# Norm, projection and flip in the logits' PSUM banks, and a row's maximum, shift and base on VectorE

## The edit

Norm, projection and flip leave the ring of `ps_tp` for fixed places in `ps_lg`, with semaphores of their own (`side_full`, `side_out`). PE waits until the last tile taken in has left `ps_lg` before it writes them, and waits for ACT's copies of them before the next logits. The logits of half 0 of the first tile move from chunk 8 to 9, flip from 9 to 8. The negated maximum (`top_of`), and shift and base (`origin`), move from ACT to VectorE. POOL runs `moments` before `scale` and the second `second_parts`.

```diff
+        SIDE = {"norm": ps_lg[:, 0, 0:512], "out": ps_lg[:, 0, 512:CH], "flip": ps_lg[:, 1, 0:512]}
...
-            if g >= 3 and n == 1 and s == 9:
+            if g >= 3 and n == 1 and s == 8:
                 yield ("flip", G - 3, 0)
...
                     for key in between(n_, g_, s_):
-                        ring[key] = len(ring)
+                        book = side if key[0] in SIDE else ring
+                        book[key] = len(book)
+                side_upto[n_, g_] = len(side)
...
                     shortfall(n, there[1])
+                    if g >= 0 and g + 2 < NP:
+                        moments(G + 2)
                     if n and g >= 2:
                         scale(g - 2, spread_1, scale_1)
                     if n:
                         second_parts(there[1])
-                    if g >= 0 and g + 2 < NP:
-                        moments(G + 2)
...
             def exps(T):
-                act.wait_ge(lg_copied, 2 * T + 2)
-                sc.activation(nmx0[:, one], mx[:, k, 0:1], ACT.Identity, scale=-1.0)
-                sc.activation(rise[:, one], mx[:, k, 0:1], ACT.Relu, bias=mx[:, k, 1:2], scale=-1.0)
-                sc.drain()
-                sc.activation(nmax[:, one], rise[:, one], ACT.Identity, bias=nmx0[:, one], scale=-1.0)
-                sc.drain()
+                act.wait_ge(nmax_ready, T + 1)
                 sc.activation(exps_of(T), exps_of(T), ACT.Exp, bias=nmax[:, one], scale=1.0,
                               accum_out=zrow[:, one]).then_inc(ex_done, 1)
-                act.wait_ge(poly_ready, T // 2 + 1)
-                sc.activation(shift[:, one], nmax[:, one], ACT.Identity, bias=nmean[:, one], scale=-1.0)
-                sc.drain()
-                sc.activation(base[:, one], shift[:, one], ACT.Identity, bias=poly[:, k, 0:1], scale=-1.0)
 
             def guess(n, T):
...
                 sc.activation(lnz[:, one], zrow[:, one], ACT.Ln, scale=1.0 / N)
+                act.wait_ge(base_ready, T + 1)
                 sc.drain()
...
+            def top_of(T):
+                k = T % 4
+                v.drain()
+                v.tensor_scalar(nmax[:, k:k + 1], mx[:, k, 0:1], mx[:, k, 1:2], -1.0, ALU.max, ALU.mult
+                                ).then_inc(nmax_ready, 1)
+
+            def origin(T):
+                k = T % 4
+                dve.wait_ge(poly_ready, T // 2 + 1)
+                v.tensor_tensor(shift[:, k:k + 1], nmean[:, k:k + 1], nmax[:, k:k + 1], ALU.subtract)
+                v.drain()
+                v.tensor_tensor(base[:, k:k + 1], poly[:, k, 0:1], shift[:, k:k + 1], ALU.subtract
+                                ).then_inc(base_ready, 1)
...
                             take_in(there[0], 1)
+                            top_of(there[0])
                         nearest(here[0])
+                        if new:
+                            origin(there[0])
...
                             take_in(there[1], 1)
+                            top_of(there[1])
...
                     nearest(here[1])
+                    if new:
+                        origin(there[1])
...
             def logits(n, g, j, half):
+                if j == 0 and half == 0 and (n or g >= 4):
+                    pe.wait_ge(side_out, side_upto[n, g - 2] if g >= 2 else side_upto[0, NP + 1])
...
+            def side_bank(what, G, n, g):
+                pe.wait_ge(lg_copied, 2 * tile_no(n, min(g + 1, NP - 1), 1) + 2)
+                if (what, G - 1, 0) in side:
+                    pe.wait_ge(side_out, side[what, G - 1, 0] + 1)
+                return SIDE[what]
...
             def norm(G):
-                bank = free_bank(ring["norm", G, 0])
+                bank = side_bank("norm", G, n, f + 2)
...
-                        if g + 2 < NP and s == 8:
+                        if g + 2 < NP and s == 9:
                             logits(n, g + 2, 0, 0)
```

More of the change, by code:

```diff
@@ L108, in gnn_block @@
         mx = sb("mx", [P, 4, 2])
-        nmx0 = sb("nmx0", [P, 4])
-        rise = sb("rise", [P, 4])
         nmax = sb("nmax", [P, 4])
@@ L208, in gnn_block @@
         lg_copied = sem("lg_copied")
+        nmax_ready = sem("nmax_ready")
+        base_ready = sem("base_ready")
         ex_done = sem("ex_done")
@@ L225, in gnn_block @@
         at_used = sem("at_used")
+        side_full = sem("side_full")
+        side_out = sem("side_out")
         sum_full = sem("sum_full")
@@ L296, in chunk @@
             return (tile_no(n, i // 16, i % 16 // 8), i % 8) if 0 <= i < 16 * NP else None
-        ring = {}
+        ring, side, side_upto = {}, {}, {}
+        SIDE = {"norm": ps_lg[:, 0, 0:512], "out": ps_lg[:, 0, 512:CH], "flip": ps_lg[:, 1, 0:512]}
         def between(n, g, s):
@@ L363, in store_z @@
             def store_z(G):
-                sp.wait_ge(tp_out, ring["out", G, 0] + 1)
+                sp.wait_ge(side_out, side["out", G, 0] + 1)
                 sp.dma_start(z_dram[G // NP, G % NP].rearrange("p j d -> p j d"), z_out[:]).then_inc(z_store, 16)
@@ L476, in _ @@
             sp.wait_ge(x2_store, 16 * NP)
-            sp.wait_ge(tp_full, ring["norm", 2 * NP - 1, 0] + 1)
+            sp.wait_ge(side_full, side["norm", 2 * NP - 1, 0] + 1)
             def load_x2(t):
@@ L667, in _ @@
                     pl.memset(xf_nat[:, :, D:D1], 1.0).then_inc(xf_ones, 1)
-                    pool.wait_ge(tp_full, ring["norm", NP - 2, 0] + 1)
+                    pool.wait_ge(side_full, side["norm", NP - 2, 0] + 1)
                     pool.wait_ge(xf_store, 16 * (NP - 1))
@@ L859, in sums_out @@
                 if G and j == 0:
-                    act.wait_ge(tp_full, ring["norm", G - 1, 0] + 1)
+                    act.wait_ge(side_full, side["norm", G - 1, 0] + 1)
                 if G and n == 0:
@@ L873, in norm_out @@
             def norm_out(G):
-                use = ring["norm", G, 0]
-                act.wait_ge(tp_full, use + 1)
-                sc.copy(xn_t[:], ps_tp[:, use % 2, :]).then_inc(tp_out, 1)
+                act.wait_ge(side_full, side["norm", G, 0] + 1)
+                sc.copy(xn_t[:], SIDE["norm"]).then_inc(side_out, 1)
             def project_out(G):
                 n, f = G // NP, G % NP
-                use = ring["out", G, 0]
-                bank = ps_tp[:, use % 2, :]
-                act.wait_ge(tp_full, use + 1)
+                bank = SIDE["out"]
+                act.wait_ge(side_full, side["out", G, 0] + 1)
                 if G:
@@ L892, in project_out @@
                     ins = sc.copy(t1_sb[off], bank[off, 256:512])
-                ins.then_inc(tp_out, 1)
+                ins.then_inc(side_out, 1)
             def flip_out(G):
-                use = ring["flip", G, 0]
-                act.wait_ge(tp_full, use + 1)
-                sc.copy(xn_t[:, 0:256], ps_tp[:, use % 2, 0:256]).then_inc(tp_out, 1)
+                act.wait_ge(side_full, side["flip", G, 0] + 1)
+                sc.copy(xn_t[:, 0:256], SIDE["flip"][:, 0:256]).then_inc(side_out, 1)
             def wh_out(G):
@@ L1073, in k_sums @@
                 else:
-                    dve.wait_ge(tp_out, ring["out", NP - 1, 0] + 1)
+                    dve.wait_ge(side_out, side["out", NP - 1, 0] + 1)
                 v.tensor_reduce(form[:, D:D1], k_part[:, n, :], AX.X, ALU.add).then_inc(ks_ready, 1)
@@ L1084, in take_in @@
                     dve.wait_ge(sum_full, NT)
-                    dve.wait_ge(tp_full, ring["out", NP - 1, 0] + 1)
+                    dve.wait_ge(side_full, side["out", NP - 1, 0] + 1)
                 dve.wait_ge(lg_full, 2 * T + half + 1)
@@ L1307, in norm_1 @@
             def norm_1(f):
-                dve.wait_ge(tp_out, ring["out", NP + f, 0] + 1)
+                dve.wait_ge(side_out, side["out", NP + f, 0] + 1)
                 dve.wait_ge(zx_load, 32 * (f + 1))
@@ L1337, in _ @@
                 take_in(first[0], 1)
+                top_of(first[0])
                 squares(NP * n)
@@ L1340, in _ @@
                 take_in(first[1], 1)
+                top_of(first[1])
+                for T in first:
+                    origin(T)
                 squares(NP * n + 1)
@@ L1593, in norm @@
                     mm = t_.transpose(bank[:, P * k:P * k + P], src, ident[:])
-                mm.then_inc(tp_full, 1)
+                mm.then_inc(side_full, 1)
             def project(G):
                 n, f = G // NP, G % NP
-                bank = free_bank(ring["out", G, 0])
-                pe.wait_ge(tp_out, ring["norm", G, 0] + 1)
+                bank = side_bank("out", G, n, f + 2)
+                pe.wait_ge(side_out, side["norm", G, 0] + 1)
                 for j in range(2):
@@ L1607, in project @@
                     mm = t_.matmul(bank[:, 256:512], w13_of(f), xn_t[:, 0:256], start=True, stop=True)
-                mm.then_inc(tp_full, 1)
+                mm.then_inc(side_full, 1)
             def flip(G):
-                bank = free_bank(ring["flip", G, 0])
+                bank = side_bank("flip", G, 1, G % NP + 3)
```

(6 more changed lines are left out.)

## The computation

```python
h = jnp.maximum(_layernorm(x), 0.0)
# first block, two steps n = 0, 1, with N = 4096, d = 128
q = Xa @ W1.T @ W2.T;  k = Xa @ W3.T
probs = softmax(q @ k.T)                       # (4096, 4096)
keep the largest of each row until their sum reaches 0.9, renormalise -> A
Xf = R @ Xf;  Xa = A @ Xa                      # R: row-normalised adj + I
Z = Z + Xf @ U1[n].T + Xa @ U2[n].T
x = x + layernorm(h + Z) * ln_g + ln_b
# second block: graph attention over adj
h = jnp.maximum(_layernorm(x), 0.0)
x = x + softmax(where(adj, leaky_relu(e_src + e_dst), -inf)) @ (h @ W)
```

## The kernel as it stood

| | before |
|---|---|
| time, median of 3 | 2550.38 us (2548.71 to 2552.89) |
| profiled execution, its time | 2553.14 us |
| its span | 2551.3 us |
| granted TensorE clock, mean | 0.911 of full |
| busy: PE, PEld | 2041.6 us (80%), 1788.0 us (70%) |
| busy: DVE, ACT, POOL | 2050.3 us (80%), 1852.5 us (73%), 772.4 us (30%) |

### Its profile

How to read it: one execution, slowest core, us unless ns; L and a number is a source line. 1 busy time by engine, 2 the same in 40 slices (tenths; PEclk the granted TensorE clock), 3 DMA queues, 4 the chain that set the end, 5 groups by cost and what they waited for, 6 DMA issues and landing times.

```text
span 2551.3 us, 44283 instructions
## 1 busy us (share of the span) xinstructions
PE 2041.6 (80%) x15407; PEld 1788.0 (70%) x15407; DVE 2050.3 (80%) x3882; ACT 1852.5 (73%) x2915; POOL 772.4 (30%) x1545
## 2 busy tenths in 40 slices
PE   6389999999899993487887786868488882899898
PEld 3168877888787891276776676767377881888888
DVE  4798888888888803988798888888988744999996
ACT  3978888788877637999877797878389621666665
POOL 3243233232433202433444343423244301111110
PEclk9689999999999996699988898989799895999999
DMA  3012222222222341022333332332133336455451
GB/s 95 4 53 91 95 93 90 83 95 92 86 91 89 101 134 27 4 87 75 74 58 77 73 82 59 68 86 62 35 79 83 104 79 202 178 196 186 176 198 57
DMA packets 77104, 235.89 MB, mean 92 GB/s; under 512 B 11424, under 2 KB 56352, under 8 KB 56352
## 3 DMA queue, kind: packets, MB, share of 16 engines
q1 hardware_dynamic: 76080, 232.50, 30.5%
q10 hardware_dynamic: 752, 0.16, 0.0%
HBM read 220.30 MB, written 12.34 MB: 91 GB/s over the span
## 4 chain that ended last, share of the span: by engine, by line
PE 33%; DVE 23%; ACT 18%; issue 11%; DVEq 9%; ACTq 3%; DMA 2%; SPq 0%; POOL 0%; POOLq 0%
PE ps_lg L1506 5%; PE ps_tp L1550 4%; PE ps_r L1560 4%; PE ps_r L1575 4%; PE ps_a L1575 4%; ACT unread L782 4%; PE ps_a L1560 4%; ACT e_ring L749 3%; DVE cand L1172 3%; DVEq L1418 3%; DVE e_ring L1408 3%; DVE w_buf L1165 3%; DVE e_ring L1087 3%; DVEq L1234 2%; PE ps_r L1710 2%
## 5 line engine op out<-in xcount | busy, mean ns | idle before, releaser
L854 ACT COPY at_ring<-ps_tp 128x512 f32<-128x512 f32 x512 | 288.8, 579 | 296.2 <-PE ps_tp L1550 291.7
L1506 PE MATMUL ps_lg<-k_t,q_cur 64*128 64x512 f32 x1024 | 291.5, 693 | 195.4 <-DVE e_ring L1087 188.9
L782 ACT ACTIVATE unread<-e_ring,minus,rate 128x4096 uint8<-128x4096 f32 x108 | 410.6, 3802 | 4.6
L1550 PE MATMUL ps_tp<-ident,e_ring 128*128 128x128 f32 x1728 | 280.8, 288 | 114.4 <-ACT at_ring L854 114.1
L1087 DVE TENSOR_SCALAR_CACHE_REDUCE e_ring<-ps_lg 128x2048 f32<-128x2048 f32 x108 | 247.5, 2292 | 122.5 <-PE ps_lg L1506 118.3
L1172 DVE MAX8 cand<-w_buf 128x8 f32<-128x256 f32 x1024 | 340.1, 411 | 0.1
L1550 PEld LDWEIGHTS ps_tp<-ident,e_ring 128*128 128x128 f32 x1728 | 207.4, 147 | 184.3 <-ACT at_ring L854 137.3
L573 POOL TENSOR_SCALAR tgt<-zrow 128x1 f32<-128x1 f32 x64 | 128.5, 2008 | 609.4 <-ACT e_ring L749 487.2
L1506 PEld LDWEIGHTS ps_lg<-k_t,q_cur 64*128 64x128 f32 x1024 | 98.4, 206 | 299.0 <-DVE e_ring L1087 194.4
L1165 DVE SCALAR_TENSOR_TENSOR w_buf<-e_ring,hi 128x4096 f32<-128x4096 f32 x54 | 242.2, 4485 | 68.5 <-ACT hi L845 60.4
L1291 DVE SCALAR_TENSOR_TENSOR e_ring<-e_ring,vst 128x4096 f32<-128x4096 f32 x43 | 191.3, 4482 | 20.7 <-issue 20.7
(11 more groups left out here) (363 smaller groups left out, 4897.1 us busy)
## 6 DMA issues: line engine op xcount, KB each, us to landing
adj_ring<-in_adjt SPq DMA_DIRECT2D x128, 1024.0 KB, 5.1
e_ring<-in_adj SPq DMA_DIRECT2D x16, 2048.0 KB, 7.9
adj_ring<-in_adj SPq DMA_DIRECT2D x16, 2048.0 KB, 7.6
q_cur<-q_scratch SPq DMA_DIRECT2D x64, 64.0 KB, 2.5
e_ring<-in_x SPq DMA_DIRECT2D x4, 512.0 KB, 6.8
z_scratch<-z_out SPq DMA_DIRECT2D x16, 128.0 KB, 1.8
k_t<-z_scratch SPq DMA_DIRECT2D x16, 128.0 KB, 2.1
k_t<-in_x SPq DMA_DIRECT2D x16, 128.0 KB, 2.3
```

Source lines behind the costliest of these rows:

```text
L782: sc.activation(unread[:], exps_of(T), (ACT.Relu, ACT.Sign)[kind], bias=minus1[:], scale=rate[:, k:k + 1], accum_out=sums[:, k, kind:kind ...
L854: sc.copy(at_ring[:, i % 4, :], ps_tp[:, use % 2, :]).then_inc(tp_out, 1)
L1506: mm = t_.matmul(ps_lg[:, u, 512 * c:512 * c + 512], q_cur[rows, g % 2, P * j:P * j + P], k_t[rows, col:col + 512], start=True, stop=True)
L1550: mm = t_.transpose(bank[:, P * i:P * i + P], exps_of(T)[:, P * blk:P * blk + P], ident[:])
```

## A guess before measuring

The first stage was taken as bound by a chain through ACT and PE (PE busy 92.64 of 100 us), the second by VectorE (91.46 of 100). 2550.4 - 21 + 8 gave about 2537 us, range 2514 to 2562.

## Timing with the edit

New time over old: 0.9852, so faster.

| | before | after |
|---|---|---|
| time, median of four | 2549.74 us | 2512.01 us (2511.43 to 2512.65) |
| ratio of the times | | 0.9852, 95% interval 0.9839 to 0.9865 |
| span of the profiled execution | 2551.3 us | 2509.8 us |
| busy: PE, PEld | 2041.6, 1788.0 us | 2014.0, 1759.6 us |
| busy: DVE, ACT, POOL | 2050.3, 1852.5, 772.4 us | 2078.4, 1777.8, 824.6 us |

The time fell by 37.7 us; a fall of 13 us had been forecast, and 2512.01 us lies just under the range of 2514 to 2562. To see where, the traces are cut at the first instruction of `border_value`, which VectorE executes once a step. From the first of these to the fifteenth is the first stage's run, from the seventeenth to the last the second's; the stretch between is the change of stage.

The account below looks back on a forecast made before the run.

Parts of the forecast that it names:

- First stage, forecast 21 us less: First attention stage, to about 930 us: 1.5 us saved in each of 14 steps, about 21 us less.
- the 1.5 us of the forecast: First stage, per step: 0.7 us for negated maximum, 0.4 for shift and base, perhaps 0.4 from the side banks.
- not 1.1: First stage, ACT's piece of the chain: first tile's five small instructions leave ACT, 0.7 us plus 0.4 us a step.
- forecast as 0.4: First stage: side banks let PE do the projection before ACT has copied the next turn, perhaps 0.4 us a step.
- some 7 us a step: First stage: PE's idle time, some 7 us a step, taken as the cap on the saving.
- Second stage, forecast 8 us more: Second attention stage, led by VectorE: 13 us of added instructions against some 5 us back, net about 8 us more.
- some 5 us: Second stage: VectorE waited 14.5 us on ACT's bound hi; some 5 us would come back.
- ACT's relief per step, forecast at 2.8 us: Second stage: ACT loses 2.8 us of work a step, set against VectorE's wait on hi.
- VectorE's cost, forecast 13 us more: Second stage: three small instructions more a tile on VectorE, 1.3 us a step over ten steps, 13 us more.
- at most 0.75: Second stage: three added VectorE instructions a tile, each 0.169 us plus 0.08 us of waiting, at most 0.75 us.
- The way to slower: Second stage: earlier moments delays hi, PE waits at logits; 3 us in 13 steps, about 2565 us; slower overall 0.24.

## Review

### Why the prediction was wrong

**Main cause.** The kernel gained 37.7 us because ACT no longer executes five small instructions per tile on its way to the exponentials, the guess and the bound hi: with those five executed on ACT again into spare tiles, and all else of the change kept, the time went from 2512.0 to 2554.7 us. Relieving ACT this way and leaving norm, projection and flip where they were took 2524.3 us; moving one group of logits by one chunk on top of that took 2510.5 us, as much as the whole change. So the places in `ps_lg` were not needed for the gain. With those places and the moved logits, but the five instructions left on ACT, the kernel took 2542.5 us where the kernel before took 2550.0.

**First stage, forecast 21 us less, measured 21.6 less.** The total was met, in part by luck. Where the granted clock was 1.00, a step took 51.8 us before and 50.3 after, the 1.5 us of the forecast. But relief of ACT alone gave 0.7 us of it and not 1.1 (10.2 us in the stage), as PE's own arm, from the norm to the next turn, ended only 0.25 us before ACT's and took over. The other 0.8 us, forecast as 0.4 and put down to the places in `ps_lg`, belongs to the move of the logits from chunk 8 to 9, which the forecast gave no price: it takes 1.92 us out of PE's arm. Beside these there was the TensorE clock, which the forecast did not have: of ten steps before, four took 1.6 us longer at a mean clock of 0.97, and after it was one, by 2.2 us. The cap of "some 7 us a step" was read wrongly, as PE's idle time of 7.4 us is that of 100 us, about 4 us in a step of 53.5; it did not bind.

**Second stage, forecast 8 us more, measured 20.6 less. This is the step that failed:** that of VectorE's waits on ACT's bound hi "some 5 us" would come back. They gave 33.3 us back, 40.3 to 7.0. Three things were wrong in it. The wait was read only from 1300 us on (14.5 us), though the stage begins at 1036 us, and 23.0 us lay before 1300. A third of it was taken as returned, though ACT's relief per step, forecast at 2.8 us, is of the size of a single such wait (40.3 us in 11); with relief of ACT alone the wait was 14.4 us. And the other half of the change was put at nothing in this stage: with norm, projection and flip in `ps_lg` and the logits and flip moved, but ACT not relieved, the wait was 23.7 us and the stage 977.4 us instead of 988.4. Which of those moves did this was not separated, nor what the mean clock of 0.89 instead of 0.88 gave in the stage.

**VectorE's cost, forecast 13 us more.** Near: its busy time in the second stage rose by 11.3 us. The three instructions took 214, 159 and 159 ns and 0.26 us of waiting, 0.8 us a tile where at most 0.75 was forecast. It was not what decided.

**The way to slower.** The feared delay through the earlier `moments` on POOL and PE's new wait at the logits was priced at 3 us in each of 13 steps. That is 39 us, which with the first stage's 21 less makes 2568 us and not 2565. The delay through `moments` is not shown: with `moments` put back the time was 2508.1 us, its interval overlapping that of the change. PE's wait did come. After the change, 1015 to 1982.8 us, PE stands still 29.3 us at the logits for something that the profile does not name, in 12 places, and no such row is there before or where norm, projection and flip stay in the ring:

```profile
PE ps_lg L1528 <- issue: 29.3, 12, 2.7
```

In one of them PE starts the logits at 1248.79 us, after 2.47 us idle, just when ACT's copy of the flip out of `ps_lg` has ended (1248.29 us, 0.40 us long). But it cost nothing that can be seen, as the kernel without it, with ACT relieved and the logits moved, took 2510.5 us.

### What to carry to other kernels

Where two engines take turns in setting the end, read every wait between them over the whole stage and not over a window, and price an engine's relief by the waits on it that the relief can close. Before crediting a change with a chain's saving, look for the second arm that ends just behind it: here PE ended 0.25 us ahead of ACT, so relief of ACT, or of PE, paid in full only with the other. Instructions with one element per row add up: five of them per tile on ACT were worth 42.7 us of 2554.7, and three on VectorE about 11 us in a stage. In the kernel before one such instruction took 0.2 to 0.3 us on ACT (`nmax`, 295 ns), and the exponentials, with 4096 elements per row, 3.71 us. The Trainium skill, "ScalarE: Activation LUTs", "Rules for kernel authors", budgets about 0.3 us for an ACTIVATE with a pointer as bias plus 0.83 ns an element, and the trace agrees in both.

### What the hardware showed that was not expected

In the first stage before, steps of 53.4 us stood among steps of 51.8 us, though all do the same work. Busy time by step, 364 to 521 us, before (window, length, PE, PEld, DVE, ACT, POOL, granted clock, DMA share, GB/s):

```profile
364.00:415.80 51.80, 48.21 (x383) 41.84 (x382) 45.18 (x95) 42.77 (x74) 17.41 (x24) 1.00 0.28 91
415.80:469.20 53.40, 49.81 (x382) 43.44 (x382) 45.23 (x95) 42.82 (x74) 17.65 (x24) 0.97 0.27 88
469.20:521.00 51.80, 48.21 (x383) 41.84 (x382) 45.17 (x95) 42.77 (x74) 17.88 (x24) 1.00 0.28 92
```

PE executes the same instructions and is busy 1.6 us longer where the mean clock is 0.97; all four long steps between 259 and 784 us show 0.97, and the six short ones 1.00. The chain of waits of the kernel before shows such a fall, just behind PE's wait of 2.44 us for ACT's copy. From 594.6 to 597.8 us the granted clock is 0.50 (1.2 GHz), from 598 to 600 us it is 1.00 (2.4 GHz), and matmuls of one kind take:

```profile
595.16 1.72 PE ps_r L1575 x8
...
598.80 0.89 PE ps_r L1575 x8
```

After the change PE's wait at that place is 1.39 us, and nine of the ten steps show a clock of 1.00 and take 50.3 to 50.6 us; the tenth shows 0.97 and takes 52.6. So part of the gain was clock: four times 1.6 us less 2.2 us is about 4 us of the first stage's 21.6.

That the shorter wait keeps the clock up is not shown. The same wait of 2.44 us stands at 541.60 us in a step that keeps 1.00. With norm, projection and flip in `ps_lg` but ACT not relieved the wait was 1.68 us (at 329.54 us), and four of ten steps still showed 0.97.
